# Cross-attention with a tree feed-forward: the split q and k pass through token pages that are not yet given out, and the last stage is reordered

**Profile.** The page is one execution under the profiler, slowest core; times in us unless marked ns, Lnnn a source line. Parts: engine busy times, 40 slices in busy tenths (PEclk is TensorE's granted clock), DMA queues, the critical chain, the costliest instruction groups (busy, mean ns, idle before and its releaser), DMA issues.

```text
span 695.4 us, 14814 instructions
## 1 busy us (share of the span) xinstructions
PE 608.6 (88%) x5131; PEld 507.2 (73%) x5131; DVE 437.7 (63%) x1511; ACT 297.2 (43%) x482; POOL 235.9 (34%) x298
## 2 busy tenths in 40 slices
PE   8677998989999999999998687699958878798997
PEld 7566787878788878887787576588836647677995
DVE  3864676878878978897888665545503423254664
ACT  3114453544444544454444430177625635632322
POOL 5600011223332333233322445400265254355341
PEclk9779999999999999999999887799979988999999
DMA  6997887889999999998895887599958977755552
GB/s 187 256 310 217 269 263 204 262 275 283 248 280 303 304 243 288 294 308 248 263 282 163 263 230 208 182 322 328 401 174 299 333 256 242 252 163 165 170 171 87
DMA packets 105015, 173.78 MB, mean 250 GB/s; under 512 B 14128, under 2 KB 73200, under 8 KB 104944
## 3 DMA queue, kind: packets, MB, share of 16 engines
q1 hardware_dynamic: 93088, 146.03, 67.3%
q0 software_dynamic: 9216, 25.18, 11.9%
q10 hardware_dynamic: 2640, 1.65, 0.9%
HBM read 92.59 MB, written 79.69 MB: 248 GB/s over the span
## 4 chain that ended last, share of the span: by engine, by line
PE 33%; DMA 20%; SPq 20%; issue 12%; another core or an unknown queue 8%; ACT 3%; DVE 3%; DVEq 0%; ACTq 0%
DMA parts_dram<-k_lo 10%; SPq L330 9%; DMA parts_dram<-q_hi 6%; PE banks L876 4%; PE banks L819 4%; PE banks L808 4%; PE banks L834 3%; PE banks L897 3%; SPq L316 3%; PE banks L524 2%; SPq L338 2%; PE banks L539 2%; DMA k<-parts_dram 2%; PE banks L865 2%
## 5 line engine op out<-in xcount | busy, mean ns | idle before, releaser
L1526 POOL DMA_INDIRECT xs_dram<-xn2s,place x96 | 95.3, 993 | 174.9 <-ACT pt L928 144.5
L1166 DVE TENSOR_REDUCE mneg<-banks 128x2 f32<-128x512 f32 x240 | 121.6, 547 | 52.2 <-PE banks L540 49.3
L928 ACT ACTIVATE pt<-banks 128x768 f32<-128x768 f32 x128 | 103.4, 810 | 113.4 <-PE banks L552 95.3
L539 PE MATMUL banks<-k,q 107*128 107x256 f32 x240 | 76.5, 370 | 24.2 <-DMA k<-parts_dram 16.1
L551 PE MATMUL banks<-q,k 109*128 109x256 f32 x256 | 74.9, 344 | 1.7
L539 PEld LDWEIGHTS banks<-k,q 107*128 107x128 f32 x240 | 46.5, 194 | 35.0 <-DMA k<-parts_dram 20.0
L1383 DVE COPY wb<-tables 128x128 f32 x96 | 21.3, 222 | 73.2 <-remote 48.4
L567 PE MATMUL banks<-pt,vp 128*32 128x256 f32 (+1 forms) x1024 | 55.8, 336 | 2.8 <-ACT pt L928 2.2
L552 PE MATMUL banks<-q,k 109*128 109x128 f32 x256 | 57.7, 225 | 0.0
L808 PE MATMUL banks<-ident,xb 128*128 128x128 f32 x288 | 42.5, 295 | 16.7 <-ACT xbT L1022 6.1
L540 PE MATMUL banks<-k,q 107*128 107x128 f32 x240 | 54.3, 226 | 0.0
(11 more groups left out here) (177 smaller groups left out, 1311.3 us busy)
## 6 DMA issues: line engine op xcount, KB each, us to landing
ys_dram<-yb SPq DMA_DIRECT2D x36, 512.0 KB
xb<-xs_dram SPq DMA_DIRECT2D x35, 512.0 KB
k<-parts_dram SPq DMA_DIRECT2D x128, 128.0 KB
q<-parts_dram SPq DMA_DIRECT2D x128, 128.0 KB
xs_dram<-zero SPq DMA_DIRECT2D x45, 256.0 KB
parts_dram<-q_hi SPq DMA_DIRECT2D x32, 256.0 KB
xs_dram<-zero SPq DMA_DIRECT2D x18, 384.0 KB, 4.8
tables<-leafw SPq DMA_DIRECT2D x16, 257.0 KB
```

What stands on the lines that cost most here:

```text
L539: mm(ps[:, 0:S], q[0:KN, t, P:S], k[0:KN, t, :], start=True, stop=True)
L928: nc.scalar.activation(pt[:, 2 * p:2 * p + 2, :], st_banks(b, p)[:, :, 0:S + P], ACT.Exp, scale=SC).then_inc(exp_sb, 1)
L1166: last = nc.vector.tensor_reduce(mneg[1 - u][:, t, 2 * j:2 * j + 2], S_BANKS[:, :, cols], axis=AX.X, op=ALU.max, negate=True)
L1526: gp.indirect_dma_start(xs_dram[tree], bass.IndirectOffsetOnAxis(ap=place[:, k:k + 1], axis=0), xn2s[m % RING][:, t, :], None).then_inc(sc ...
```

**Starting point.**

| quantity | value |
|---|---|
| time, median of 3 (lowest to highest) | 700.37 us (700.3 to 707.21) |
| the profiled execution's own time | 697.41 us |
| its span in the trace | 695.4 us |
| TensorE busy | 608.6 us (88%) |
| VectorE busy | 437.7 us (63%) |
| ScalarE busy | 297.2 us (43%) |
| GpSimd busy | 235.9 us (34%) |
| moved by DMA | 173.78 MB, mean 250 GB/s |

**Computes.**

```python
def reference(x, ctx, ...):                      # x, ctx: [16, 256, 256] float32
    x = x + xattn(layernorm(x), ctx)             # causal, 16 heads of 16, weights w_q w_k w_v w_o
    y = layernorm(x)
    q, k, v = fff(y, "q"), fff(y, "k"), fff(y, "v")
    attn = softmax(einsum("bqd,bkd->bqk", q, k) / sqrt(256))
    return x + einsum("bqk,bkd->bqd", attn, v)

def fff(x, tree):                                # one leaf of 16 for each token
    cur = 0
    for _ in range(4):
        cur = 2 * cur + 1 + (x @ node_w[cur] + node_b[cur] >= 0)
    leaf = cur - 15
    return relu(x @ w1[leaf] + b1[leaf]) @ w2[leaf] + b2[leaf]     # 256 -> 64 -> 256
```

**Change tried.** The buffer `parts_dram` is gone. The parts of batch b are stored into a group of four pages of `xs_dram` that no token has been given yet, and loaded from there; the last batch uses `spare_dram`. What they leave behind in rows that no token fills is finite, so those pages are no longer zeroed: only the first six groups are. The high part of q is stored once instead of twice, and the load reads it twice by a broadcast; the two loads of k become one, and each store covers one of the two 128-row halves. A scatter now waits for the loads of the batches whose parts lay in the pages that it may fill. In stage three the first transposes wait for four batches of k instead of 13, the wait for the last block's output moves behind the first scores, five batches of k instead of three are gathered during the stage, and the product with v of a batch follows one batch later.

```diff
...
-STACKS = 4
-QP, KP = 3, 2
-UNLOADS = 16 * (QP + KP)
+STACKS = 3
+UNLOADS = 16 * 4 * C
+ZERO_GROUPS = 6
...
-KB = 13
+KB = 11
+K_FIRST = 4
+V_AHEAD = 2
...
-        parts_dram = [nc.dram_tensor(f"parts_dram{i}", [2, C, QP, P, S], FP, kind="Internal").ap() for i in range(2)]
+        spare_dram = [nc.dram_tensor(f"spare_dram{m}", [P, 4 * D], FP, kind="Internal").ap() for m in range(2)]
...
+        def group(i):
+            g, tree = i // TREES, i % TREES
+            return xs_dram[tree].rearrange("(s g) d -> s (g d)", g=BLOCKS)[:, 4 * g * D:4 * (g + 1) * D]
+        def bounce(b, m):
+            return group(ZERO_GROUPS + 2 * b + m) if b < NB - 1 else spare_dram[m]
+        def last_bounce(m):
+            used = min(16 + 2 * m, BLOCKS - 1)
+            return (TREES * (used // 4) + TREES - 1 - ZERO_GROUPS) // 2
...
+        def k_sem(b):
+            return k_in[0 if b < K_FIRST else 1 if b < KB else 2 + (b - KB) % 2]
+        def k_count(b):
+            return 16 * T * (K_FIRST if b < K_FIRST else KB - K_FIRST if b < KB else (b - KB) // 2 + 1)
...
-            def landed(n):
-                return 16 * STACKS * n
             def unload(b, n, s, m):
                 hi, lo, hi_sem, lo_sem = ((q_hi, q_lo, qh_sb, ql_sb), (k_hi, k_lo, kh_sb, kl_sb))[m]
-                if m == 0:
-                    for r in range(4):
-                        ge(sp, stacked[r][s], landed(n))
                 sp.wait_ge(hi_sem, b + 1)
                 sp.wait_ge(lo_sem, b + 1)
-                for r, part in enumerate((hi, lo, hi) if m == 0 else (hi, lo)):
-                    sp.dma_start(parts_dram[s][m, :, r].rearrange("c p k -> p c k"), part[s][:].bitcast(FP)).then_inc(unloaded[s], 16)
+                for r, part in enumerate((hi, lo)):
+                    for c in range(C):
+                        slots = (2 * c + r) * HQ * DK
+                        to = bounce(b, m)[slots:slots + HQ * DK, :].rearrange("s (n k) -> s n k", n=4)
+                        sp.dma_start(to, part[s][:, c, :].bitcast(FP)).then_inc(unloaded[s], 16)
             def stack(b, s, r, ms=(0, 1)):
                 ge(sp, st_ps, PAIRS * (b - 2) + 2 * r + 2)
                 c, par = r // HQ, r % HQ
                 hs = slice(4 * r, 4 * r + 4)
-                for m, full in enumerate((q4, k4)):
-                    src = parts_dram[s][m, c].rearrange("r (d e n) k -> e (r d) (n k)", e=HQ, n=4)[par]
-                    if m in ms:
+                for m in ms:
+                    src = bounce(b, m)[c * 2 * HQ * DK:(c + 1) * 2 * HQ * DK, :].rearrange("(i e) n -> e i n", e=HQ)[par]
+                    if m == 0:
                         for x in range(2):
-                            first = x * DK if m == 0 else 0
-                            sp.dma_start(full[s][2 * DK * x:2 * DK * (x + 1), hs, :].bitcast(FP).rearrange("p h k -> p (h k)"),
-                                         src[first:first + 2 * DK, :]).then_inc(stacked[r][s], 16)
-            def zero_pages(b):
-                k = 3 if b <= 3 else 2
-                done = zeroed_first if b <= 3 else zeroed[b % 2]
-                for tree in range(TREES):
-                    sp.dma_start(by_page(xs_dram[tree])[:, zero_from(b):zero_from(b + 1), :],
-                                 zero[:, 0:k * D].rearrange("p (r d) -> p r d", d=D)).then_inc(done, 16)
-            def zero_after(b):
-                sp.wait_ge(zeroed[b % 2], 16 * TREES * ((b - 4) // 2))
-                zero_pages(b)
+                            sp.dma_start(q4[s][2 * DK * x:2 * DK * (x + 1), hs, :].bitcast(FP).rearrange("p h k -> p (h k)"),
+                                         src[DK * x:DK * (x + 1), :].unsqueeze(0).to_broadcast([2, DK, 4 * S])
+                                         ).then_inc(stacked[r][s], 16)
+                    else:
+                        sp.dma_start(k4[s][0:KS, hs, :].bitcast(FP).rearrange("p h k -> p (h k)"),
+                                     src.unsqueeze(0).to_broadcast([2, 2 * DK, 4 * S])).then_inc(stacked[r][s], 16)
+            def zero_group(i):
+                sp.dma_start(group(i), zero[:]).then_inc(zeroed, 16)
...
-                if b <= NB:
-                    zero_pages(b)
-                if b == NB + 1:
-                    zero_after(b + 1)
+                if 0 <= b < ZERO_GROUPS // 2:
+                    for i in range(2):
+                        zero_group(2 * b + i)
...
-                    sp.wait_ge(unloaded[u], UNLOADS * (n + 1) + 16 * QP)
+                    sp.wait_ge(unloaded[u], UNLOADS * (n + 1) + UNLOADS // 2)
...
-                for b in (-2, -1):
-                    zero_pages(b)
...
-            pe.wait_ge(y_sb, Q)
-            def transposes(i, u):
-                b = i * U + u
+            pe.wait_ge(xbT_sb, Q)
+            pe.wait_ge(h_sb, 2 * Q)
+            def transposes(b):
                 if b == 0:
                     pe.wait_ge(q_in, 16 * NB * T)
-                    pe.wait_ge(k_in, 16 * KB * T)
-                if b >= KB:
-                    pe.wait_ge(k_late[b - KB], 16 * T)
+                if b in (0, K_FIRST) or b >= KB:
+                    pe.wait_ge(k_sem(b), k_count(b))
...
-                b, w = i * U + u, u % 2
+            def probs_T(b):
+                w = b % 2
+                if b == 0:
+                    pe.wait_ge(y_sb, Q)
...
-            def finals(i, more):
-                for u in range(U):
-                    if u + 2 < U or more:
-                        transposes(i + (u + 2) // U, (u + 2) % U)
-                    probs_T(i, u)
-                    if u + 1 < U or more:
-                        scores(i + (u + 1) // U, (u + 1) % U)
-                    values(i, u)
-            transposes(0, 0)
-            scores(0, 0)
-            transposes(0, 1)
-            finals(0, True)
-            for i in range(1, NB // U - 1):
-                finals(i, True)
-            finals(NB // U - 1, False)
+            transposes(0)
+            scores(0)
+            transposes(1)
+            for b in range(NB):
+                if b + 2 < NB:
+                    transposes(b + 2)
+                probs_T(b)
+                if b + 1 < NB:
+                    scores(b + 1)
+                if b >= 1:
+                    values(b - 1)
+            values(NB - 1)
...
-                    gp.wait_ge(zeroed_first, 16 * TREES * 6)
-                else:
-                    gp.wait_ge(zeroed[(m + 3) % 2], 16 * TREES * ((m + 1) // 2))
+                    gp.wait_ge(zeroed, 16 * ZERO_GROUPS)
+                if tree == 0 or m >= NB - 4:
+                    last = last_bounce(m)
+                    for b in (last - 1, last):
+                        for r in range(4):
+                            gp.wait_ge(stacked[r][b % 2], 16 * STACKS * (b // 2 + 1))
...
-            for tree, rows_all, done, count in ((0, q_all, q_in, NB * T), (1, k_all, k_in, KB * T)):
+            for tree, rows_all, done, count in ((0, q_all, lambda b: q_in, NB * T), (1, k_all, k_sem, KB * T)):
...
-                gp.wait_ge(tq_ps, b + 1)
...
-            for i in range(NB // U):
-                for u in range(U):
-                    gather(i, u)
-                    b = i * U + u - U
-                    if 0 <= b < NB - KB:
-                        for t in range(T):
-                            gather_row(1, (KB + b) * T + t, k_all, k_late[b])
+            for b in range(NB):
+                gather(b // U, b % U)
+                late = KB + b - V_AHEAD
+                if KB <= late < NB:
+                    ge(gp, k_sem(late), k_count(late) - 16 * T)
+                    for t in range(T):
+                        gather_row(1, late * T + t, k_all, k_sem(late))
...
```

More of the change, by code:

```diff
@@ L157, in build @@
         xn2s = [at(f"xn2s{i}", [P, T, D]) for i in range(RING)]
-        b2raw, zero = at("b2raw", [P, TREES, D]), at("zero", [P, 3 * D])
+        b2raw, zero = at("b2raw", [P, TREES, D]), at("zero", [P, 4 * D])
         scope.close()
@@ L194, in build @@
         x_in, c_in, xr_in = sems("x_in"), sems("c_in"), sems("xr_in")
-        zeroed_first, zeroed = sem("zeroed_first"), sems("zeroed")
+        zeroed = sem("zeroed")
         (stats1, aggr1, var1, rstd1, xn_done, xnT_ps, xnT_sb, q_ps, qh_sb, ql_sb, k_ps, kh_sb, kl_sb,
@@ L218, in build @@
         xb_first = sem("xb_first")
-        q_in, k_in, k_late = sem("q_in"), sem("k_in"), sems("k_late", NB - KB)
+        q_in, k_in = sem("q_in"), sems("k_in", 4)
         v_in = sems("v_in", U)
@@ L239, in pipeline @@
                 step(b, b // 2, b % 2)
-        def zero_from(b):
-            return 3 * (b + 2) if b <= 4 else 18 + 2 * (b - 4)
         def by_page(ap):
             return ap.rearrange("(s g) d -> s g d", g=BLOCKS)
+        def group(i):
[6 more added lines that the diff above has]
+            return (TREES * (used // 4) + TREES - 1 - ZERO_GROUPS) // 2
         def al(m, k):
@@ L411, in step @@
                             load_table(1 if b <= NB else 2, (b - NB + 1) % 2 * 2 + k)
```

(57 more changed lines are left out.)

**Effect.** The edit cost 68.0% of the run time.

The changed kernel takes 1178.12 us (median of 10, 1173.93 to 1181.03) beside 701.12 us for the kernel before (median of 10); the ratio is 1.6795, with a 95% interval of 1.6744 to 1.6846. The prediction was 686 us, between 679 and 697.

The account below looks back on a forecast made before the run. Between 60 and 383 us it saw two close limits, TensorE (304.27 of 323 us) and DMA (0.88 share). Gains of 11 (waits for k), 2 (ramp) and 1 (stage three) made 14 us: 700.4 to 686 us, range 679 to 697.

Parts of the forecast that it names:

- The traffic was to fall: Stage one: about 1 MB of some 6 MB less for each batch, DMA share from 0.88 to about 0.74.
- 11 us of these were to come back: Stage one's steady part: of 16.1 us that scores wait for loads of k, 11 us would be regained.
- which were to go out 2 to 3 us earlier: SyncE's queue: without zero fills ahead, stores of k go out 2 to 3 us earlier, against a 1.3 us wait.
- The relief itself: Stage one's steady part: less DMA traffic and earlier stores of k shorten the scores' waits, 11 of 16.1 us.
- In the ramp 2 us were to be gained: Ramp, ahead of stage one's steady part: 2.4 MB of zero fills leave, counted as 2 us gained.
- In stage three 1 us was to be gained: Stage three: earlier start and later product with v spare about 2 us, probabilities cost about 1: net 1 us.
- the second batch's probabilities: Stage three: with less work ahead of them, these cost about 1 us of the 2 us spared.
- The way to a slower kernel that was named: Stage one: 4 KB pieces 48 KB apart delay k by 2 us in 14 batches, 725 us; slower had chance 0.07.

**Why the prediction was wrong.**

The forecast was a gain of 14 us, to 686 us; the changed kernel took 1178.12 us beside 701.12. The main cause of the 477 us is the shape of the new loads. The change makes one transfer out of two by a broadcast, so that the source has an outer dimension of 2, and such loads used no more than the full time of two of the 16 DMA engines. In a stretch of the changed kernel with little but these loads in flight, their queue used 12.5% of the 16 engines and all traffic came to 54 GB/s; stage one moved 262 GB/s before. With the broadcasts alone replaced by plain loads, the changed kernel took 710.59 us beside 696.77; with a broadcast for k alone put into the kernel before, that took 977.04 us; and when the outer dimension of 2 stepped to other rows instead of repeating them, 967.38 us. So it is the size of the outer dimension, not the repeated row and not the page buffers. The Trainium skill (DMA: Bandwidth & Descriptors, in the rules for kernel authors) states that an outermost dimension of size c below 16, for instance a leading zero-stride broadcast of c copies, confines the whole DMA to at most c engines; the trace's 2 of 16 agrees, and the run with other rows shows that the zero stride is only an instance. No load with another small outer size was run. A transfer with one dimension more is not slow by itself: the store of the high part of q in the kernel before has three, with 128 outermost, and took 4.4 to 6.4 us on the chain in the steady part.

Point by point:

- The traffic was to fall by about 1 MB of some 6 MB for each batch, and the DMA share with it from 0.88 to about 0.74: this is the step that failed. The bytes fell as counted, 173.78 to 153.84 MB, and with plain loads the share did come to 0.76. But the sum treated the 16 engines as one pool that any transfer can use, and priced transfers by bytes over 262 GB/s without asking how many engines each can spread over; the form of the new loads stood in it at nothing. The share fell to 0.29 while the time grew, and that was the sign of the loss: loads held to the time of two engines, the rest mostly idle. Rough arithmetic would have found it: the loads of q and k are 2.1 MB for each batch, at 54 GB/s 39 us, where a batch took 23 us. It takes some 50 us in the changed kernel, where these engines carry their part of the other traffic too.
- The scores waited 16.1 us for k, and 11 us of these were to come back: the wait was the right one to look at, and it grew to 278.2 us. With the broadcasts undone it was 18.1 us, and 11.7 us when q's four plain loads for each group of heads became three.
- The zero fills stood ahead of the stores of k in SyncE's queue, which were to go out 2 to 3 us earlier without them: the fills were priced by their bytes, while that queue spends some 0.4 to 0.8 us on each transfer in the kernel before. In the changed kernel the number of transfers falls only through the broadcasts (12 loads for each batch instead of 16). With plain loads, q, which is stored once, needs four loads where it needed two, and the change has 39 transfers for each batch instead of 31 (eight more loads, three more stores, three fills less); the queue then issued for 42.6 of 46 us instead of 33.4. Cutting the loads of q in the kernel before into four, with the same bytes, cost 3.6%; taking four transfers for each batch out of the changed kernel with plain loads brought its ratio from 1.0179 to 1.0082. So the number of transfers has a price of its own. That the price is the queue's time to issue them, and not what smaller transfers cost the engines, is argued, not shown.
- The relief itself was sized fairly once it could show. From the first scores of the second batch to those of the last, the same matmuls took 323.1 us before, 325.3 us in the changed kernel with four plain loads of q for each group of heads, and 315.2 us with three: there 7.9 of the expected 11 us are gained. This is read from one execution of each.
- In the ramp 2 us were to be gained: it is made of the same loads and went from 60 to 142 us. With plain loads the scores of the second batch still began at 44.1 us (four loads of q) and 42.4 us (three) instead of 38.8. There too the queue had more to issue: for four loads of q it took 1.71 us before, for the eight in their place 3.55 us.
- In stage three 1 us was to be gained: the new last stage alone, in the kernel before, gave a ratio of 1.0022 (0.9987 to 1.0056), nothing that can be measured. The forecast took about 1 us off for the second batch's probabilities; in the changed kernel TensorE waited 1.40 us for these, but 6.97 us for the third batch's, which no term had.
- The way to a slower kernel that was named, 725 us from pieces 48 KB apart, was the wrong one. The last batch passes through a dense spare buffer and its loads of k took 20.84 and 17.75 us, like those from the pages.

What stays open: with three loads of q for a head group the kernel is still 0.8% slower than before. In the traces the loss lies ahead of the steady part (3.6 us) and after the last batch's scores began (7.4 us); what brings it about, the queue, the pages or the last stage behind them, was not tried.

**What to carry to other kernels.**

Before pricing a transfer by its bytes, look at the outer dimension of its source: with 2 there, these loads got the time of two engines out of 16, and two plain transfers of 32 rows are far better than one of 64 with a broadcast in front. When waits for DMA grow while the mean DMA share falls, read the share of the queue as a number of engines (12.5% is 2 of 16). And keep two accounts for a queue that issues transfers, one of bytes and one of their number: here the queue issued for 73% of the time before (33.4 of 46 us), and eight transfers more for each batch with the same bytes cost 25 us.

**What the runs showed of the hardware that was not expected.**

- Transfers with no broadcast suffer too. With a broadcast for k alone, the store of q_hi on the chain took 11 to 15 us for most batches, where it took 4.4 to 6.4 us before, and the load of the context (`ct`) took 11.2 us to land instead of 3.9 (medians of 16). In the changed kernel the load of x took 13.5 us to land (median of 16).
- Issuing itself can slow down behind such loads. In the changed kernel one issue of the load of x took 6.98 us in SyncE's queue, where it is 0.59 us in the kernel before:

```profile
168.34 0.51 SPq L348 DMA_DIRECT2D k<-xs_dram  x1
168.89 6.98 SPq L311 DMA_DIRECT2D xt<-x  x1
```

- The loads of q and of k in the changed kernel, though separate transfers in flight at the same time, together used 12.5% of the engines and not 25%: they seem to fall on the same two.
